# Half of the expert weights loaded and split during the expert tiles instead of in attention

## What was changed

The weights of experts 0 to 3 and the first two pieces of expert 4 are still loaded in attention, but two pieces a step and not four; the other loads are issued after the b2 load. The split of experts 4 to 7 (16 pieces) is done in expert steps 0 to 7, two pieces each: on ScalarE before gelu parts 1 and 3, on GpSimd between the two scatters and after them. TensorE waits for `w_lo` at steps 1 to 8. b2 is kept where wah and wal were, and its load waits for `slot_ps`. `steps[:, 0]` is -1, so every expert gets at least one tile; the number of tiles stays 23.

```diff
@@ -60,8 +60,8 @@
         w2l = sb("w2l", [P, E * FC * D], fp16)
         stage = sb("stage", [P, 2, 1024])
 
-        wah = sb("wah", [P, 4, KT, D], fp16)
-        wal = sb("wal", [P, 4, KT, D], fp16)
+        wa2 = sb("wa2", [P, 2, 4, KT, D], fp16)
+        wah, wal = wa2[:, 0, :, :, :], wa2[:, 1, :, :, :]
         wr = sb("wr", [P, KT, E])
         brb = sb("brb", [P, E])
         bob = sb("bob", [P, D])
@@ -139,7 +139,7 @@
         notfirst = flatPT[:, 2048:2048 + E * B // 2].bitcast(fp16)
         tile_nos = flatPT[:, 2112:2112 + NS * B].bitcast(fp16).rearrange("p (j i) -> p j i", i=2 * B)
         slot_nos = [w[:, :, :, :].rearrange("p n k i -> p (n k i)").rearrange("p (r i) -> p r i", i=2 * B) for w in (wah, wal)]
-        b2b = stage[:, :, :].rearrange("p a (e d) -> p (a e d)", d=D)
+        b2b = wa2[:, :, :, :, :].rearrange("p r n k i -> p (r n k i)").bitcast(fp32)
         hot_slot = flatPT[:, 0:2048].bitcast(fp16)\
             .rearrange("p (r i) -> p r i", i=2 * B)
         hot_val = flatQK[:, 2 * B * NS:2 * B * 4 * NS].rearrange("p (v j i) -> p v j i", v=3, i=2 * B)
@@ -219,22 +219,22 @@
 
 
             for t in range(3):
+                step(t, t % 2, t // 2)
+            with eng.Fori(1, 3) as i:
+                step(i * 2 + 1, 1, i)
+                step(i * 2 + 2, 0, i + 1)
+            for t in range(G - 1, G + 2):
+                step(t, t % 2, t // 2)
+
+        def batch_in(t, bb, late):
+
+            return not known(t) or 0 <= 2 * t - 2 + bb - late < B
+
+        def expert_steps(eng, step):
+
+            for t in range(10):
                 step(t, t % 2)
-            with eng.Fori(1, 3) as i:
-                step(i * 2 + 1, 1)
-                step(i * 2 + 2, 0)
-            for t in range(G - 1, G + 2):
-                step(t, t % 2)
-
-        def batch_in(t, bb, late):
-
-            return not known(t) or 0 <= 2 * t - 2 + bb - late < B
-
-        def expert_steps(eng, step):
-
-            for t in range(4):
-                step(t, t % 2)
-            with eng.Fori(2, (NT - 2) // 2) as i:
+            with eng.Fori(5, (NT - 2) // 2) as i:
                 step(i * 2, 0)
                 step(i * 2 + 1, 1)
             for t in range((NT - 2) // 2 * 2, NT + 2):
@@ -350,7 +350,7 @@
                 sp.wait_ge(s["kl_ready"], g + 1)
                 store_parts(k_dram, p, (2, 3, 2), "k_stored")
 
-            def step(t, p):
+            def step(t, p, e):
                 if known(t) and t == 0:
                     store_k(t, p)
                 if has(t, 0, G - 1):
@@ -359,8 +359,6 @@
                     load_deltas(t, p)
                     own_wait(sp, "k_stored", 48 * (t + 1))
                     load_stacks(KS, k_dram, p)
-                if has(t, 1, E):
-                    load_w(t, 1)
                 if batch_in(t, 0, 2):
                     put_xn2(2 * t - 4, 0)
                 if has(t, 0, G):
@@ -373,22 +371,22 @@
                     put_x1(2 * t - 3, 1)
                 if has(t, 0, G - 1):
                     load_x(t + 1)
-                if has(t, 0, E):
-                    load_w(t, 2)
+                if has(t, 0, G):
+                    load_w(e + p, 2 * (1 - p))
                 if batch_in(t, 1, 2):
                     put_xn2(2 * t - 3, 1)
-                if has(t, 0, E):
-                    load_w(t, 3)
                 if batch_in(t, 1, 1):
                     put_x1(2 * t - 2, 0)
                 if has(t, 0, G - 1):
                     store_k(t + 1, 1 - p)
-                if has(t, 0, E - 1):
-                    load_w(t + 1, 0)
+                if has(t, 0, G):
+                    load_w(e + p, 2 * (1 - p) + 1)
 
             attention_steps(sp, step)
-            sp.wait_ge(s["w_lo"], 4 * E)
+            sp.wait_ge(s["slot_ps"], 1)
             sp.dma_start(b2b, b2.rearrange("(a e) d -> a (e d)", a=1).to_broadcast([P, E * D])).then_inc(s["b2_moved"], 16)
+            for k in range(2 * E + 2, 4 * E):
+                load_w(k // 4, k % 4)
 
 
         @block.gpsimd
@@ -427,7 +425,8 @@
                                  allow_small_or_imprecise_dtypes=True)
 
             iota(rev[:, :], [[-1, E]], E, 0)
-            iota(steps[:, :], [[TW, B]], 0, 0)
+            link(iota(steps[:, :], [[TW, B]], 0, 0))
+            link(pool.memset(steps[:, 0:1], -1.0))
             iota(tokval[:, :, :], [[0, 2], [S, B]], -T, 1)
             iota(tile_no[:, :], [[1, NS]], 0, 0)
             iota(part_no[:, :], [[0, 1]], 0, 1).then_inc(s["const_ready"], 1)
@@ -470,23 +469,19 @@
                             exp_lo(b, 0)
                         if has(t, 0, G):
                             x_plus_bo(t, p)
-                        if has(t, 0, E):
-                            piece_lo(t, 0)
+                        if has(t, 0, G):
+                            piece_lo(e, 2 * p)
                         if batch_in(t, bb, 1):
                             rstd_2(b - 1)
-                        if has(t, 0, E):
-                            piece_lo(t, 1)
                     else:
                         if batch_in(t, bb, 0):
                             exp_lo(b, 0)
                         if has(t, 0, G - 1):
                             rstd_1(t + 1)
-                        if has(t, 0, E):
-                            piece_lo(t, 2)
+                        if has(t, 0, G):
+                            piece_lo(e, 2 * p + 1)
                         if batch_in(t, bb, 1):
                             rstd_2(b - 1)
-                        if has(t, 0, E):
-                            piece_lo(t, 3)
 
             attention_steps(pool, step)
             pool.wait_ge(s["po_ps"], B)
@@ -515,13 +510,15 @@
                                             in_offset=bass.IndirectOffsetOnAxis(ap=idxg[:, 2 * p + i:2 * p + i + 1], axis=0))\
                         .then_inc(rows_in[p], 16)
 
-            def scatter(j, p):
+            def scatter(j, p, between):
                 pool.wait_ge(s["yy_ready"], j + 1)
                 wait(pool, "added", 32 * j)
                 pool.tensor_copy(idxs, slot_rows[:, bass.ds(j * 2, 2)]).then_inc(s["idxs_ready"], 1)
                 own_wait(pool, "idxs_ready", j + 1)
                 for i in range(2):
                     if i:
+                        if between is not None:
+                            piece_lo(*between)
                         own_wait(pool, "added", 32 * j + 16)
                     pool.indirect_dma_start(out=out, out_offset=bass.IndirectOffsetOnAxis(ap=idxs[:, i:i + 1], axis=0),
                                             in_=yw[p][:, i, :], in_offset=None, compute_op=ALU.add)\
@@ -533,8 +530,13 @@
             def step(t, p):
                 if has(t, 0, NT - 2):
                     gather(t + 2, p)
+                late = [(E // 2 + t // 2, 2 * (t % 2) + n) for n in range(2)] if known(t) and t < E else [None, None]
                 if has(t, 2, NT + 2):
-                    scatter(t - 2, p)
+                    scatter(t - 2, p, late[0])
+                elif late[0] is not None:
+                    piece_lo(*late[0])
+                if late[1] is not None:
+                    piece_lo(*late[1])
 
             expert_steps(pool, step)
             pool.wait_ge(s["added"], 32 * NT)
@@ -618,14 +620,12 @@
                             qk_hi(t, 0, pA, "q")
                         if new and known(t) and t == 0:
                             qk_hi(t, 2, pB, "k")
-                        if new:
-                            piece_hi(t, 0)
                         if att:
                             exps(b, 3)
                         if batch_in(t, bb, 2):
                             xn2_T(b - 2)
                         if new:
-                            piece_hi(t, 1)
+                            piece_hi(e, 2 * p)
                     else:
                         if att:
                             act.wait_ge(s["mT_ps"], b + 1)
@@ -640,8 +640,6 @@
                             exps(b, 2)
                         if has(t, 0, G - 1):
                             ctx_hi(t + 1)
-                        if new:
-                            piece_hi(t, 2)
                         if att:
                             exps(b, 3)
                         if has(t, 0, G - 1):
@@ -649,7 +647,7 @@
                         if batch_in(t, bb, 2):
                             xn2_T(b - 2)
                         if new:
-                            piece_hi(t, 3)
+                            piece_hi(e, 2 * p + 1)
 
             attention_steps(act, step)
 
@@ -663,10 +661,15 @@
                     act.wait_ge(s["gT_ps"], t + 1)
                     copy(xT[:, 2 * p, :, :], (pA, pB)[p][:, :].rearrange("p (k n) -> p k n", k=KT))\
                         .then_inc(s["gh_ready"], 1)
+                if known(t) and t == 0:
+                    for n in range(2):
+                        piece_hi(E // 2, n)
                 if has(t, 1, NT + 1):
                     j = t - 1
```

(5 more changed lines are left out.)

## The program it belongs to

```python
x = x + attention(layernorm(x), ctx, tau, side, Wq, bq, Wk, bk, Wv, bv, Wo, bo)   # B=16, S=128, D=256, 16 heads
xf = layernorm(x).reshape(B * S, D)
scores = xf @ Wr + br                                    # E = 8 experts
_, top_idx = jax.lax.top_k(scores, 2)
mask = jax.nn.one_hot(top_idx, E).sum(-2) > 0
router_weights = jax.nn.softmax(jnp.where(mask, scores, -jnp.inf), axis=-1)
h = jax.nn.gelu(jnp.einsum('td,edp->etp', xf, W1) + b1[:, None, :])      # W1: (8, 256, 1024)
y = jnp.einsum('etp,epd->etd', h, W2) + b2[:, None, :]                   # W2: (8, 1024, 256)
x = x + jnp.einsum('te,etd->td', router_weights, y)
```

## Baseline

| what | before |
| --- | --- |
| median of 3 runs | 600.29 us (599.93 to 600.86) |
| profiled execution, its own time | 598.38 us |
| span of its profile | 596.7 us |
| busy PE, DVE, ACT, POOL | 463.2, 343.0, 243.4, 262.4 us |
| mean granted clock of TensorE | 0.876 |
| loads of a weight piece (512 KB), x32 | 5.6 us from issue to landing |
| GpSimd's split of a piece (L440), w1 | 2142 ns |
| ScalarE's part of a piece (L546) | 1057 ns |
| first matmul of the tiles (L1018) | at 325.60 us |

### Its profile

The page is one execution under the profiler, slowest core; times in us unless marked ns, Lnnn a source line. Parts: engine busy times, 40 slices in busy tenths (PEclk is TensorE's granted clock), DMA queues, the critical chain, the costliest instruction groups (busy, mean ns, idle before and its releaser), DMA issues.

```text
span 596.7 us, 14061 instructions
## 1 busy us (share of the span) xinstructions
PE 463.2 (78%) x4655; PEld 369.6 (62%) x4656; DVE 343.0 (57%) x666; ACT 243.4 (41%) x510; POOL 262.4 (44%) x270
## 2 busy tenths in 40 slices
PE   2526777867678676776339999999999999999970
PEld 2423545554455454545225888888889888989860
DVE  6216678787785969685561655455455464464520
ACT  2314645463645455573001453353353352443510
POOL 6204435354545354451405253554554544544332
PEclk9957878797976889895558999999999999999995
DMA  4364656464627273630201123223322332332122
GB/s 129 123 168 116 178 138 179 129 186 118 201 85 190 70 193 114 175 112 27 98 0 53 38 36 47 44 53 44 52 46 43 53 51 38 60 46 45 19 29 25
DMA packets 44492, 53.01 MB, mean 89 GB/s; under 512 B 4488, under 2 KB 40808, under 8 KB 44328
## 3 DMA queue, kind: packets, MB, share of 16 engines
q1 hardware_dynamic: 35624, 40.46, 23.8%
q0 software_dynamic: 8832, 12.06, 12.5%
HBM read 35.72 MB, written 16.79 MB: 88 GB/s over the span
## 4 chain that ended last, share of the span: by engine, by line
PE 58%; DVE 20%; DMA 9%; issue 5%; ACT 4%; SPq 2%; POOL 1%; DVEq 0%; ACTq 0%; POOLq 0%
PE bank L1018 26%; PE bank L1311 19%; DVE mx L767 3%; DVE mm L775 3%; ACT PT L586 2%; DMA QK<-q_dram 2%; DVE PT L782 2%; PE bank L1289 2%; DMA q_dram<-qkc 2%; DVE rs L711 2%; PE bank L1100 1%; PE bank L1270 1%; DMA out_dram<-xn,wr 1%; PE bank L1042 1%; PE bank L1105 1%
## 5 line engine op out<-in xcount | busy, mean ns | idle before, releaser
L1311 PE MATMUL bank<-w2h,QK 128*128 x736 | 124.1, 273 | 0.0
L1018 PE MATMUL bank<-xT,w1h 128*128 128x256 f16 x736 | 121.8, 273 | 0.1
L1018 PE MATMUL bank<-xT,w1l 128*128 128x256 f16 x368 | 100.3, 273 | 0.0
L1311 PE MATMUL bank<-w2l,QK 128*128 x368 | 100.3, 273 | 0.0
L673 ACT ACTIVATE PT<-bank,bcols 128x256 f32<-128x256 f32 x184 | 73.3, 476 | 11.8 <-PE bank L1018 11.6
L1311 PEld LDWEIGHTS bank<-w2h,QK 128*128 128x128 f16 x736 | 72.0, 98 | 8.3
L1018 PEld LDWEIGHTS bank<-xT,w1h 128*128 x736 | 71.9, 98 | 8.4 <-issue 0.3
L999 DVE TENSOR_TENSOR QK<-PT,QK 128x512 f16<-128x512 f32 x92 | 63.7, 692 | 7.6
L526 POOL DMA_INDIRECT out_dram<-x,wr x24 | 39.6, 1651 | 42.4 <-DMA out_dram<-x,wr 34.6
L767 DVE TENSOR_REDUCE mx<-bank 128x4 f32<-128x512 f32 x64 | 43.5, 682 | 19.4 <-PE bank L1101 19.4
L782 DVE TENSOR_TENSOR PT<-PT 128x512 f16<-128x512 f32 x48 | 35.6, 742 | 31.6 <-ACT PT L586 31.6
(11 more groups left out here) (182 smaller groups left out, 846.4 us busy)
## 6 DMA issues: line engine op xcount, KB each, us to landing
stage<-in_L_ffn_W_dram SPq DMA_DIRECT2D x32, 512.0 KB, 5.6
k_dram<-qkc SPq DMA_DIRECT2D x24, 128.0 KB
QK<-k_dram SPq DMA_DIRECT2D x16, 192.0 KB
q_dram<-qkc SPq DMA_DIRECT2D x24, 128.0 KB
QK<-q_dram SPq DMA_DIRECT2D x16, 192.0 KB
xn_dram<-xn SPq DMA_DIRECT2D x17, 128.0 KB, 4.6
xin<-in_x_dram SPq DMA_DIRECT2D x8, 256.0 KB, 4.1
cin<-in_ctx_dram SPq DMA_DIRECT2D x8, 256.0 KB, 5.8
```

The costliest lines, as they stand in the source:

```text
L1018: ins = pe.matmul(ps, lhs(a, k), rhs(b_, k), start=first and k == 0 and i == 0, stop=last and k == KT - 1 and i == 2)
L1311: ins = pe.matmul(ps, (hh, hl)[a][p][:, c, i * P:(i + 1) * P], (w2h, w2l)[b_][:, bass.ds(e2 * (FC * D) + c * D, D)], start=(c == 0 and a = ...
```

## Expected

Attention was taken as a relay between engines, with GpSimd's split holding VectorE, and the experts as bound by TensorE until late pieces close a loop. 600.3 - 20 + 8 + 37 + 11 = 636 us, 8 in 10 between 614 and 653.

## Timing with the edit

Run time went up by 5.9%.

The changed kernel takes 638.12 us (median of 4 runs, 631.13 to 643.17) against 600.11 us (599.77 to 600.86): ratio 1.0587, 95% interval 1.0538 to 1.0636. It is slower, by 38 us between these medians. The profiled execution of it has a span of 634.6 us against 596.7 us.

A forecast was written before the change was run, and what follows sets the result against it.

The forecast's parts named there:

- The loop in steps 3 to 7: Experts, steps 3 to 7: the late pieces' load, split and scatter turn takes about 18 us against 10.9; 37 us together.
- Step 8, where TensorE waits for the last piece: Experts, step 8: last piece is split 9.4 us after the scaled rows are ready, nothing overlaps; 11 us more.
- The b2 load: Before the tiles: the load starts only once slot_ps is signalled, half its size lands in 5.6 us; 8 us added.
- Attention: Attention steps: taking away splits and half the weight traffic saves 20 us.
- one held operation of VectorE: Attention: GpSimd's split holds VectorE's L775, about 18 us in 16 calls; removing it saves some 15 us.
- half the weight traffic: Attention: half the weight traffic beside the q and k round trips gives a few us more.
- The other side: Experts: loads land early, ScalarE's waits fit a tile's slack, nothing is lost; 588 us; chance of faster 0.07.

## Looking back

### Why the prediction was right in its sum, and in which terms it was not

The main cause of the 38 us: the late half of the weights is loaded and split in a loop that is longer than a tile, and TensorE then waits for the last piece. With four buffers for the late pieces instead of two the scatters of the first to the last tile lie 262.2 us apart instead of 279.5 (238.4 before the change); with TensorE's wait for the pieces one step later 268.3; with both 251.0, and the kernel takes 607.38 us instead of 638.12.

636 us was predicted and 638 measured, but two misses cancelled: the loop cost 8.8 us less than its term, attention (all before the slot products, the matmuls near the end of routing) gave 8.2 us less than its term. That the sum came so near is luck: with either miss alone it would have been some 8 us off, still inside the stated range of 614 to 653.

- **The loop in steps 3 to 7** (predicted 18 us a turn, from one tile's scatter to the next, 37 us over five). Its own terms add to 17.8 us, by which five turns cost 34.5 us and not 37. The mechanism was right: a load waits for the split two pieces back, the split stands behind a scatter, and the scatter waits for ScalarE, which waits for the load. A turn is 16.5 to 17.1 us and five cost 28.2 us. With four buffers a turn fell to 13.2 us. Within it, the load of 512 KB was taken at 5.6 us, its landing beside attention's traffic; here it lands in 3.4 us. The second scatter starts 4.5 us after the copy that opens a tile's scatters, where 5.7 was summed. Left out was what lies between the last gelu and the end of the scaling: VectorE's cast and its addition of b2, so 2.9 us and not 0.9 us (372.28 to 375.20).
- **Step 8, where TensorE waits for the last piece** (predicted 11 us). Measured 12.3 us, and 11.2 us came back when the wait was put one step later. In it is a term that was not priced: after its rest TensorE ran at a granted clock of 0.50, and one half tile took 7.34 us instead of 5.24.
- **The b2 load** (predicted 8 us before the tiles start). VectorE's first copy behind the slot products starts 4.8 us later, and the chain has the load for 4.81 us. Another 3.9 us, not foreseen, are lost from there to the first scatter. It is the loop again, already in its first step: the buffers are full with the two pieces loaded in attention, GpSimd splits them only behind three gathers, and the load of the next piece, on the chain for 3.73 us, starts at 321.34, when the first of these splits ends, and not at 308.8, when b2 has landed. The sum of 8.7 us comes out near 8 for a reason that is only about half the one given.
- **Attention** (predicted 20 us saved, 15 of them on one held operation of VectorE). This is the step that failed: 11.8 us came in the two profiled executions; the same attention ended between 291.2 and 299.6 us in four of them, so 8 to 16 us. Two things were wrong. The few us expected from half the weight traffic did not show: with the loads put back without their splits the slot products started at 295.3 us, as changed. And the split that holds VectorE's 128x32 tensor_scalar is not the removed one in both halves of a step, as was assumed. In one half it is the step's first split, which stays; in the other the removed split was the one, but the split that stays now waits for ScalarE's high half and lands in its place. Timelines, first before the change, then changed:

```profile
186.17 2.12 POOL L440 TENSOR_TENSOR w1l<-stage,w1h 128x1024 f32 x1
186.19 2.13 DVE L775 TENSOR_SCALAR mm<-mx 128x32 f16<-128x32 f32 x1
...
164.04 2.12 POOL L439 TENSOR_TENSOR w1l<-stage,w1h 128x1024 f32 x1 [1.74 <-ACT w1h L548]
164.27 1.92 DVE L778 TENSOR_SCALAR mm<-mx 128x32 f16<-128x32 f32 x1
...
180.15 2.12 POOL L439 TENSOR_TENSOR w2l<-stage,w2h 128x1024 f32 x1 [0.96 <-ACT w2h L548]
180.60 2.22 DVE L785 TENSOR_TENSOR PT<-PT 128x512 f16<-128x512 f32 x1
```

Of its 16 calls 11 were held before and 7 are changed, and on the chain of waits it gave back 3.0 us (16.7 to 13.7) where 15 were predicted. What attention gained came from its neighbours: on the chain the 128x2 multiplication before the layer norm fell from 9.1 to 1.1 us (1295 to 150 ns on average) and the operation behind the tensor_scalar from 6.2 to 1.4, while the subtraction of the exponentials rose from 11.5 to 12.8 (746 to 848 ns) and the last scaling of the second layer norm from 1.1 to 2.3. VectorE's part of that chain fell from 115.8 to 103.4 us. VectorE's groups of the changed kernel, 40 to 260 us:

```profile
L785 DVE TENSOR_TENSOR PT<-PT 128x512 f16<-128x512 f32 x45 | 38.2, 848 | 29.2 <-ACT PT L588 29.0
L778 DVE TENSOR_SCALAR mm<-mx 128x32 f16<-128x32 f32 x16 | 14.9, 932 | 0.6
```

The cause named for attention's gain, GpSimd's splits, is supported: with two subtractions a step put back on GpSimd alone, attention ended 25 us later. But that is more than twice the gain, and GpSimd's own instructions took 18.9 us of the chain there, where they had none before the change, so it does not show that the 11.8 us are VectorE's held time alone. Whether ScalarE's removed part gave anything was not tried.

- **The other side**, 588 us if the tiles lost nothing, did not come. Even without both waits the kernel takes 607.38 us: a turn is then 13.2 us, since VectorE's cast, 0.42 us of work, lasts 3.3 us twice in a turn beside GpSimd's late splits. That is a cost which the sum did not have, hidden as long as the loop is the longer. That the cast is held by GpSimd is read from the times; no run took it away.

### What to carry to other kernels

A stage in which one engine is full can take in work of others only if the whole ring closes within one period: buffer freed, load landed, converted, used, result stored, buffer freed. Write that ring down in the order of each engine's program; it is the last item behind a store that frees the buffer, not the busy share, that counts (GpSimd was busy for 29.93 of the 50 us from 350 to 400 us). Here the late work wanted more buffers than the early work (17.3 us), and the wait on its last item placed where the item is needed (11.2 us). And before taking work away from a helper engine, see which of its instructions holds which of another's, and where the ones that stay will then stand: here the bytes cost nothing that showed, the helper's instructions did, and part of the hold came back at another place.

### What the runs showed of the hardware

- A cast of 128x512 from fp32 to fp16 on VectorE, 0.42 us alone, lasted 3.3 us beside an indirect scatter issue followed by a 128x1024 subtraction on GpSimd: held through more than one GpSimd instruction.
- A 128x32 tensor_scalar on VectorE, 0.18 us alone, lasted 1.4 to 2.1 us in attention of the changed kernel whenever it met a 2.1 us subtraction of 128x1024 on GpSimd (7 of 16 calls).
- A load of 512 KB landed in 5.6 us (median) beside attention's traffic before, and in 3.4 us on the chain in the tiles. For this the Trainium skill (SBUF — State Buffer, section "The DMA setup-cost knee") has a fit of about 2 us and the bytes at 436 GB/s, by which I estimate 3.2 us; the trace agrees in the tiles.
- Attention that is the same by the program ended between 291.2 and 299.6 us in four profiled executions.
